# The graph attention of the next pass, with both norms behind it, computed in the tail of the current pass

### What does this kernel compute?

```python
h = tok(x)                                  # a table of 64 rows, one a token id
h = h + L0_attn(layernorm(h), edge_index)   # graph attention, 8 heads of 8
#   inside: softmax over allowed edges, values, @ Wo, + its own input, norm with gamma and beta
h = h + L0_ffn(layernorm(h))                # routed lattice, top 6 of 64
h = h + L1_attn(layernorm(h));  h = h + L1_ffn(layernorm(h))
h = h + L2_attn(layernorm(h));  h = h + L2_ffn(layernorm(h))
h = h + L3_attn(layernorm(h));  h = h + L3_ffn(layernorm(h))   # 8 experts, top 2
return h
```

### What was edited?

For the passes behind the first, the rest of the graph attention and the norm ahead of the lattice move into the pass before. The edge counts take the place of four `hold` products of the second layer's experts, and the weights follow there on VectorE. `graph_values` stands behind the attention of the last layer, `graph_divided` behind the norm that follows it, `graph_sums` ahead of the last expert norm's turn. The statistics and scaling of the graph norm stand between VectorE's copies of the hidden rows, and the lattice norm behind the last copy. The attention's output is a tile of its own (`ao`), and the projected output and the token's own row are summed in PSUM (two products into one group) rather than on VectorE. Several `hold` counts become smaller for these passes. The first pass runs the same functions at its start, and the last pass prepares nothing.

```diff
@@ GpSimd
+                def graph_rsqrt(ahead):
+                    for c in CH:
+                        pool.wait_ge(a0_var, (i + ahead) * A_PASS["a0_var"] + c + 1)
+                        nc.gpsimd.tensor_tensor(rstd[c][:, 0:2], st[c][:, 2, 0:2],
+                                                half[:, 0:1].to_broadcast([P, 2]), ALU.pow).then_inc(a0_rstd, 1)
...
+                if i + 1 < PASSES:
+                    graph_rsqrt(1)
@@ TensorE
-            def graph_rows(c):
+            def graph_edges(c):
 
                 for t in TILES:
                     for j in TILES:
-                        mm(bank(c, 3)[:, T + t * D:T + (t + 1) * D], allow[:, j, t * P:(t + 1) * P], hot[c][:, j, :],
-                           start=(j == 0), stop=(j == 1))
-                for t in TILES:
-                    last = mm(bank(c, 3)[:, t * P:(t + 1) * P], hotT[c][0:D, t * P:(t + 1) * P],
-                              tabs[:].rearrange("p a b -> p (a b)"))
-                last.then_inc(a0_rows, 1)
+                        last = mm(bank(c, 3)[:, T + t * D:T + (t + 1) * D], allow[:, j, t * P:(t + 1) * P], hot[c][:, j, :],
+                                  start=(j == 0), stop=(j == 1))
+                last.then_inc(a0_edges, 1)
+            def graph_values(ahead):
...
+            def graph_sums(ahead):
+
+                for c in CH:
+                    pe.wait_ge(a0_out, due(a0_out, c + 1, ahead))
+                    for t in TILES:
+                        last = turn(bank(c, 1)[0:D, t * P:(t + 1) * P], ao[c][:, t, :])
+                    last.then_inc(a0_outT_ps, 1)
+                for c in CH:
+                    for t in TILES:
+                        mm(bank(c, 0)[:, P + t * D:P + (t + 1) * D], hotT[c][0:D, t * P:(t + 1) * P], tabs[:, 0, :])
+                for c in CH:
+                    pe.wait_ge(a0_outT, due(a0_outT, c + 1, ahead))
+                    for t in TILES:
+                        mm(bank(c, 0)[:, t * D:(t + 1) * D], hotT[c][0:D, t * P:(t + 1) * P], tabs[:, 1, :],
+                           start=True, stop=False)
+                        last = mm(bank(c, 0)[:, t * D:(t + 1) * D], xT[c][0:D + 1, t * P:(t + 1) * P], w("L0_Wo"),
+                                  start=False, stop=True)
+                    last.then_inc(a0_sum_ps, 1)
...
+                    graph_values(0)
+                    hold(0, 3)
+                    graph_sums(0)
+                else:
+                    sequences_out()
 
                 n = TURN["L0_ffn_in"]
-                hold(0, 25)
+                hold(1, 25 if i == 0 else 4)
...
+                if i > 0:
+                    pe.wait_ge(closed, due(closed, 0))
                 project(TURN["L0_ffn_in"], xT, wide("L0_gate"))
...
-                hold(3, 4)
+                if i + 1 < PASSES:
+                    for c in CH:
+                        graph_edges(c)
+                else:
+                    hold(3, 4)
...
+                if i + 1 < PASSES:
+                    pe.wait_ge(a0_probs, due(a0_probs, 2, 1))
...
-                features("L3_qkv_in", xc, busy=25)
+                if i + 1 < PASSES:
+                    graph_values(1)
+                features("L3_qkv_in", xc, rest=0, busy=25 if i + 1 == PASSES else 3)
                 project(TURN["L3_qkv_in"], xT, wide("L3_wqkv"))
                 hold(0, 4)
+                if i + 1 < PASSES:
+                    pe.wait_ge(a0_out, due(a0_out, 2, 1))
...
-                features("L3_moe_in", [xd[c][:].rearrange("p t a d -> p t (a d)") for c in CH], P, busy=11)
-                project(TURN["L3_moe_in"], xT2, w("L3_router"), busy=2)
+                if i + 1 < PASSES:
+                    graph_sums(1)
+                features("L3_moe_in", [xd[c][:].rearrange("p t a d -> p t (a d)") for c in CH], P, rest=1, busy=11 if i + 1 == PASSES else 2)
+                project(TURN["L3_moe_in"], xT2, w("L3_router"), busy=2 if i + 1 == PASSES else 0)
                 for y in range(8):
                     t, j = y // 4, y % 4
                     for c in CH:
+                        if y == 0 and i + 1 < PASSES:
+                            pe.wait_ge(a0_sum, due(a0_sum, c + 1, 1))
@@ VectorE
+                def graph_sum(ahead):
+
+                    for c in CH:
+                        dve.wait_ge(a0_sum_ps, due(a0_sum_ps, c + 1, ahead))
+                        done(v.tensor_tensor(sq[c][:], tv(bank(c, 0)[:, P:2 * P]), bcast_heads(vecs[:, 1, :], 2), ALU.add))
+                        v.tensor_copy(xn[c][:], tv(bank(c, 0)[:, 0:P])).then_inc(a0_sum, 1)
...
+                if i + 1 < PASSES:
+                    graph_weights(1)
                 for c in CH:
                     for t in TILES:
                         dve.wait_ge(f2_y, due(f2_y, 2 * c + t + 1))
...
                     v.tensor_tensor(xc[c][:], x3[c][:], bcast(rstd[c][:, 0:2], D), ALU.mult).then_inc(rows_ready, 1)
-                for c in CH:
-                    dve.wait_ge(proj_ready, due(proj_ready, nth(6, c)))
+                if i + 1 < PASSES:
+                    graph_divided(1)
+                for c in CH:
+                    dve.wait_ge(proj_ready, due(proj_ready, nth(5, c)))
...
-                route(8, 8, 2)
+                if i + 1 < PASSES:
+                    graph_sum(1)
+                route(7, 8, 2)
...
                 for part in range(6):
+                    if i + 1 < PASSES:
+                        if part in (1, 2):
+                            graph_stats(1, part - 1)
+                        if part in (3, 4):
+                            graph_centred(part - 3)
+                        if part == 5:
+                            graph_scaled(1, 0)
                     dve.wait_ge(f4_turned, due(f4_turned, nth(part, 1)))
                     kw, wd = (P, 512) if part < 5 else (80, T)
                     v.tensor_copy(hidT[1][part][0:kw, :], bank(1, MOE_BANK[part % 3])[0:kw, 0:wd]).then_inc(f4_hT[1], 1)
+                if i + 1 < PASSES:
+                    graph_scaled(1, 1)
+                    statistics("L0_ffn_pre", h)
+                    normed("L0_ffn_pre", h, xd, ahead=1)
                 dve.wait_ge(f4_rows, due(f4_rows, 1))
```

More of the change, by code:

```diff
@@ L39 @@
 TURN = {n: i for i, n in enumerate([
-    "L0_attn_out", "L0_ffn_in", "L1_attn_in", "L1_ffn_in", "L2_attn_in", "L2_ffn_in",
+    "L0_ffn_in", "L1_attn_in", "L1_ffn_in", "L2_attn_in", "L2_ffn_in",
     "L3_attn_in", "L3_qkv_in", "L3_moe_in"])}
 NORM = {n: i for i, n in enumerate([
-    "L0_attn_post", "L0_ffn_pre", "L0_ffn_post", "L1_attn_pre", "L1_k", "L1_ffn_pre",
+    "L0_ffn_pre", "L0_ffn_post", "L1_attn_pre", "L1_k", "L1_ffn_pre",
     "L2_attn_pre", "L2_ffn_pre", "L3_attn_pre", "L3_ffn_pre", "L3_rms1", "L3_rms2"])}
@@ L53 @@
 A_PASS = {
-    "rstd_ready": 24, "l1_roped": 4, "l1_scales": 8, "a0_counts": 2, "a0_rows": 2, "a0_scores": 2,
-    "a0_probsT_ps": 2, "a0_avT_ps": 2, "a0_avT": 2, "a0_av": 2, "rows_turned": 18, "projection_ready": 18, "lattice_turned": 2 * 2 * LT,
+    "rstd_ready": 22, "l1_roped": 4, "l1_scales": 8, "a0_counts": 2, "a0_edges": 2, "a0_out": 2, "a0_outT_ps": 2, "a0_outT": 2, "a0_sum_ps": 2, "a0_sum": 2, "a0_var": 2, "a0_rstd": 2, "a0_scores": 2,
+    "a0_probsT_ps": 2, "a0_avT_ps": 2, "a0_avT": 2, "a0_av": 2, "rows_turned": 16, "projection_ready": 16, "lattice_turned": 2 * 2 * LT,
     "lattice_sum": 2 * 2 * LT, "lattice_p": 2, "lattice_p_turned": 1, "lattice_p_rows": 1, "lattice_p_stored": 16, "lattice_twice": 2,
@@ L233, in build @@
         gmax = sb2("gmax", [P, 16])
+        ao = sb2("ao", [P, 2, D])
         qa = pT
@@ L283, in build @@
         proj_ready = sem("projection_ready")
-        a0_counts, a0_rows, a0_pen, a0_scores, a0_max, a0_exp, a0_probs, a0_probsT_ps, a0_probsT, a0_avT_ps, a0_avT, a0_av = [
-            sem("a0_" + n) for n in ("counts", "rows", "pen", "scores", "max", "exp", "probs", "probsT_ps", "probsT", "avT_ps", "avT", "av")]
+        a0_counts, a0_edges, a0_pen, a0_scores, a0_max, a0_exp, a0_probs, a0_probsT_ps, a0_probsT, a0_avT_ps, a0_avT, a0_av = [
+            sem("a0_" + n) for n in ("counts", "edges", "pen", "scores", "max", "exp", "probs", "probsT_ps", "probsT", "avT_ps", "avT", "av")]
+        a0_out, a0_outT_ps, a0_outT, a0_sum_ps, a0_sum, a0_var, a0_rstd = [
+            sem("a0_" + n) for n in ("out", "outT_ps", "outT", "sum_ps", "sum", "var", "rstd")]
         shifted = sem("logits_shifted")
@@ L422, in add_turned @@
                     nc.gpsimd.tensor_tensor(att[c][:, t, :], att[c][:, t, :], qb[c], ALU.add).then_inc(q_roped, 1)
-                for n in ("L0_attn_post", "L0_ffn_pre", "L0_ffn_post", "L1_attn_pre", "L1_k", "L1_ffn_pre",
+                def graph_rsqrt(ahead):
[3 more added lines that the diff above has]
+                                                half[:, 0:1].to_broadcast([P, 2]), ALU.pow).then_inc(a0_rstd, 1)
+                if i == 0:
+                    graph_rsqrt(0)
```

(152 more changed lines are left out.)

4 lines of the change are left out of this document (2 added, 2 removed), and 2 rows, old and new, of the table A_PASS.

### What did one profiled run look like?

How to read it: one execution, slowest core, us unless ns; L and a number is a source line. 1 busy time by engine, 2 the same in 40 slices (tenths; PEclk the granted TensorE clock), 3 DMA queues, 4 the chain that set the end, 5 groups by cost and what they waited for, 6 DMA issues and landing times.

```text
span 1149.3 us, 20746 instructions
## 1 busy us (share of the span) xinstructions
PE 1059.2 (92%) x7951; PEld 757.5 (66%) x7951; DVE 770.1 (67%) x2902; ACT 519.6 (45%) x1394; POOL 152.0 (13%) x152
## 2 busy tenths in 40 slices
PE   5899899899899999899989989999989989989987
PEld 4767565677658666666657766666756866567764
DVE  7867688555577678665565778665565778844556
ACT  6714289222444259431452439631253428922244
POOL 1000340000001170000001044000100125000010
PEclk9999999999999999999999999999999999999999
DMA  8005000000001300000000500000000400000000
GB/s 228 2 1 116 1 1 2 1 1 1 1 6 40 76 1 2 1 1 1 1 1 6 116 1 1 1 1 1 1 1 6 106 11 1 1 1 1 1 1 5
DMA packets 6718, 21.46 MB, mean 19 GB/s; under 512 B 3474, under 2 KB 4307, under 8 KB 4828
## 3 DMA queue, kind: packets, MB, share of 16 engines
q1 hardware_dynamic: 6620, 20.15, 7.6%
HBM read 19.10 MB, written 1.05 MB: 18 GB/s over the span
## 4 chain that ended last, share of the span: by engine, by line
PE 63%; DVE 23%; ACT 6%; POOL 5%; issue 2%; DMA 1%; SPq 0%; POOLq 0%; DVEq 0%
PE ps L447 47%; PE ps L451 16%; POOL rstd L409 5%; DVE att L2054 2%; DVE parts L1521 2%; ACT pr L1198 2%; DVE qT L2054 1%; ACT pT L1133 1%; DVE xc L1968 1%; DVE mv L1525 1%; DVE xn L1560 1%; DVE att L1839 1%; DMA vecs<-in_vecs 1%; ACT prT L1188 1%; DVE mx L1700 1%
## 5 line engine op out<-in xcount | busy, mean ns | idle before, releaser
L447 PE MATMUL ps<-pack_early 128*128 128x128 f32 x1766 | 229.3, 280 | 0.2
L447 PEld LDWEIGHTS ps<-pack_early 128*128 128x128 f32 x1766 | 211.0, 193 | 11.9 <-issue 10.2
L409 POOL TENSOR_TENSOR rstd<-st,half 128x2 f32<-128x2 f32 x96 | 68.6, 728 | 903.2 <-DVE st L1528 780.8
L1172 ACT ACTIVATE pr<-ps,nb,exs 128x128 f32<-128x128 f32 (+1 forms) x256 | 126.9, 513 | 1.0 <-DVE nb L1628 1.0
L451 PE MATMUL ps<-pack_early,pr 128*128 128x128 f32 x536 | 79.2, 282 | 15.2 <-DVE pr L1638 7.4
L451 PEld LDWEIGHTS ps<-pack_early,pr 128*128 128x128 f32 x536 | 57.2, 141 | 42.5 <-DVE pr L1638 14.3
L1152 ACT ACTIVATE xT<-ps 64x256 f32<-64x256 f32 (+1 forms) x56 | 21.2, 379 | 136.3 <-PE ps L451 136.3
L1621 DVE TENSOR_REDUCE mx<-ps 128x2 f32<-128x256 f32 (+1 forms) x128 | 65.3, 552 | 15.6 <-PE ps L447 14.5
L447 PE MATMUL ps<-pack_late,xT 128*128 128x64 f32 (+4 forms) x288 | 67.3, 368 | 3.9 <-DVE sm L1847 3.7
L1638 DVE TENSOR_SCALAR pr<-pr,rr 128x128 f32<-128x128 f32 (+1 forms) x256 | 64.6, 317 | 2.3
L1243 ACT ACTIVATE zT<-ps 128x512 f32<-128x512 f32 x80 | 44.3, 595 | 39.4 <-PE ps L451 39.4
(11 more groups left out here) (335 smaller groups left out, 1974.3 us busy)
## 6 DMA issues: line engine op xcount, KB each, us to landing
att<-prob_by_expert SPq DMA_DIRECT2D x16, 512.0 KB, 7.9
qT<-prob_by_expert SPq DMA_DIRECT2D x8, 512.0 KB, 13.6
pack_late<-in_late SPq DMA_DIRECT2D x1, 2752.0 KB
pack_early<-in_early SPq DMA_DIRECT2D x1, 704.5 KB, 5.6
w<-in_late SPq DMA_DIRECT2D x2, 340.0 KB
pack_early<-in_early SPq DMA_DIRECT2D x1, 544.0 KB
att<-in_ids SPq DMA_DIRECT2D x1, 512.0 KB
prob_by_expert<-prT SPq DMA_DIRECT2D x4, 128.0 KB, 2.2
```

Source lines behind the costliest of these rows:

```text
L409: nc.gpsimd.tensor_tensor(rstd[c][:, 0:2], st[c][:, 2, 0:2], half[:, 0:1].to_broadcast([P, 2]), ALU.pow).then_inc(rstd_ready, 1)
L447: return nc.tensor.matmul(o, l, r, start=start, stop=stop, **k)
L1172: last = a(pr[c][:, 3 * P * e + at:3 * P * e + at + wd], bank(c, e)[:, at:at + wd], ACT.Exp, bias=nb[c][:, 2 * t + e:2 * t + e + 1], scale ...
```

### How fast was the old version?

| what | value |
|---|---|
| median of 3 runs | 1157.85 us (1152.86 to 1159.99) |
| profiled execution, time | 1151.06 us |
| profiled execution, span | 1149.3 us |
| TensorE busy | 1059.2 us (92%) |
| VectorE busy | 770.1 us (67%) |
| ScalarE busy | 519.6 us (45%) |
| GpSimd busy | 152.0 us (13%) |
| TensorE's granted clock, of full speed | 0.99 |

### Did it help?

Change in run time: -3.0%.

The changed kernel takes 1121.05 us (median of 4 runs, 1116.89 to 1123.26) against 1158.09 us before, a ratio of 0.9704 with a 95% interval of 0.9667 to 0.9741: faster by 37 us. The profiled executions are only 28.0 us apart (spans 1149.3 and 1121.3 us), because that of before was 7 us quicker than its median and that of the changed kernel 2 us slower than its own. The traces are compared with each other, and only ratios are taken from the medians.

A forecast was written before the change was run, and what follows sets the result against it. The prediction took one dependent chain, not the amount of work, to bound the kernel around the pass boundary. Each boundary saves 15.3 us less 0.5 charged; three times 14.8, or 44 us, off 1157.85 gives 1113 us, range 1104 to 1124.

The forecast's parts named there:

- The main cause: Pass boundary: one dependent chain, not the amount of work, binds; taking the walk out of three boundaries saves 15.3 us each.
- The second norm: Lattice norm before the row turn: took 3.0 us, now starts behind the last hidden-row copy, done about when TensorE comes.
- Hiding most of the moved work: Work moved into the pass before: must hide in places where engines have room or wait; only 0.5 us charged.
- the edge weights on VectorE: Graph attention's weights: go where the chain is 16.2 us of TensorE alone, so VectorE has room.
- Transposes, copies and values: Behind the last layer's attention: 4.9 us of work fits the 6.3 us TensorE waits for two norms, displacing fillers.
- The graph attention's division: Tail, on VectorE: will in part delay the projected rows taken next; covered with the sums by 0.5 us.
- Statistics and scaling between the copies of the hidden rows: Graph norm's work on VectorE in the tail: taken as free, since TensorE leads that chain.
- The charge of 0.5 us for division and sums: Each new tail: the division's delay of the projected rows and the sums together cost 0.5 us.
- The way to the other side: Each new tail: fewer fillers lower TensorE's clock, 16 us of work takes twice as long, about 1161 us; slower 0.02.
- keep its walk at no cost: Start of the first pass: it keeps the walk; the gain counts three boundaries only, with no added cost there.

### Why was the prediction right, and which term was off?

The forecast was 1113 us, with 1104 to 1124, and 1121.05 was measured. The gain is one dependent walk that left three pass boundaries, 45.3 us by the traces; costs that the forecast had at 1.5 us or at nothing took back 17.6 of them. That the time still lies inside the range is in part luck. These terms add to 27.7 us and the two profiled executions are 28.0 us apart, while the medians are 37 us apart; off 1158.09 the terms give about 1130, an estimate, and a second measurement of the same kernel gave 1129.22, with the kernel before at 1153.35 beside it.

Here the tail is the stretch from the last attention's division to the end of the last experts' hidden rows, the boundary the stretch from there to the lattice logits of the next pass, a filler a `hold` product that nothing reads, and a turn a transpose by TensorE.

**The main cause held.** The prediction took the pass boundary to be bound by one dependent walk through the graph attention, its projection and two norms, and expected 15.3 us less at each of three boundaries. The changed kernel's traces show 15.1: from the end of the experts' hidden rows to the lattice logits it went from 29.21 to 14.13 us, 45.3 us in all three. That it is the walk and not TensorE's load was shown by cutting the same fillers from the kernel before and moving nothing: as few products, boundaries of 31.0 to 31.3 us, and a ratio of 1.0088 (1.0049 to 1.0127), slower. With only the projection, the sums and the two norms put back at the start of each pass, the boundary was 24.7 to 26.2 us and the kernel took 1146.74 us.

**The second norm kept pace.** It was expected ready about when TensorE came for its rows. The turn of the sequences' output and the turn of the second lattice rows stand 1.33 us apart (348.14 and 349.47), with four fillers and the first rows between.

**Hiding most of the moved work held.** From the masked inputs of the experts ahead of the last layer (`L2`) to the last attention's division the changed kernel's first profiled run takes 38.31 to 38.32 us where the kernel before took 38.30, so the edge weights on VectorE are free there. In the second profiled run two of the three passes took 39.94 us, with the clock at its half level for 3.4 us behind the edge counts; the kernel before shows that in none of its four passes. Whether the edge counts bring it is not shown. Transposes, copies and values fit into the wait for two norms: division to normed rows is 5.91 us in both traces. The graph attention's division does not delay the projected rows (7.22 us from the attention's division to their first copy before, 7.22 to 7.23 after). Statistics and scaling between the copies of the hidden rows are free: the copies take 7.82 us in both.

**The charge of 0.5 us for division and sums is the term that was mis-sized.** The tail grew by 3.8, 4.3 and 4.1 us (45.78 to 49.60, 50.07 and 49.89), 12.2 us in all against 1.5 forecast. The division costs nothing; the sums cost it all. TensorE was expected to be waiting there while VectorE makes a norm. Instead the block of sums, sixteen products and turns in order ahead of the rows' turn, became the chain itself: from the end of the output projection to the second rows' turn the 3.2 us of before became 5.8. Putting the block back at the pass start, and the fillers that stood in its place, returned the tail to 45.76 us. With the sums made by products 128 columns wide in place of 64, and four fillers, the clock stayed up in two of three tails and the tail was 47.4 us. So at full clock the block costs 1.6 us in that form. If the narrow form costs the same at full clock, which no run shows, the half clock makes the other 2.2 to 2.7 us. The wide products without the fillers, at half clock for 10.2 us, gave tails of 49.25 to 49.58 us, 1.8 to 2.2 us more than with them.

**The way to the other side came true in kind, not in size.** The prediction named a fall of TensorE's clock in each new tail, 16 us of work at half speed, as the strongest way to a slower kernel, and held it unlikely. It happened in all three tails of both profiled runs, for 10.2 us each, and cost 1.8 to 2.7 us apiece by the differences above. A likely reason that it cost no more, argued from the trace: VectorE's rows for the last experts, 9.8 us before and 10.1 after in the first tail, pace the stretch behind the block. That the page before showed no low slice was no argument, for it showed the clock with the fillers in place: the kernel before with the fillers cut and nothing moved fell to half clock in each tail too. The Trainium skill, page "TensorE: Matmul & The Clock Gate", section "HAM oscillation — how this bites in real kernels", puts such falls down to waits in which TensorE idles. This case differs: by the profile TensorE was busy 4.60, 4.47 and 4.47 of the 4.60 us ahead of the three falls, and 4.34 of 4.60 us in the same place before the change, where no fall came. What brings the clock down behind this block stays open: wider products alone did not end the fall, four fillers alone shortened it, and both together ended it in two of three tails.

**The first pass was not unchanged.** The prediction let it keep its walk at no cost. From the graph attention's division to the lattice logits it took 10.42 us before and 15.78 and 14.27 us in the two profiled runs of the changed kernel: the same block stands ahead of 25 fillers, the clock fell there too, and the fillers took 8.22 and 7.30 us instead of 5.80, longer than the wait they fill. The fall is not all of it: with the wide products and no fall behind the block the same stretch took 12.58 us, and 13.39 with four fillers more.

**The account of the profiled pair:** 45.3 us less at boundaries, 12.2 more in tails, 5.4 more in the first pass's start, 3.0 less in the setup ahead of it, and 2.7 more between the lattice logits and the division of the attention ahead of the last layer's. That is all of the 28.0 us. The 3.0 and the 2.7 us are not put down to the change. The setup took 75.2 and 78.9 us in two runs of the changed kernel; and between lattice and that attention, where the change alters no work, the kernel before takes 144.2 to 147.5 us within one run and the changed kernel 145.5 to 150.3, with half-clock stretches at other places in each pass. Such spread, seen also in the 0.9704 of the first and the 0.9768 of the second measurement, is why the medians do not settle differences of half a per cent. No run has the narrow block in a tail at full clock.

### What carries over to other kernels?

A dependent walk that left a boundary was worth its whole length here, and the chain of waits before the change gave that length well (15.3 us forecast, 15.1 measured). Work that replaces fillers in an in-order queue has to be sized as work on the chain: add up its products against the wait at its new place, and look at the granted clock behind it, since fillers may be what kept it up: the kernel before with its fillers cut and nothing moved was 0.9% slower, with new half-clock stretches. Fillers counted for a wait at 2.4 GHz can outlast that wait when the clock falls (25 of them took 8.22 us instead of 5.80), so a fall ahead of them lengthens the wait as well.

### What did the runs show of the hardware that was not expected?

The granted clock fell from 2.4 to 1.2 GHz behind a stretch in which TensorE was busy 4.47 to 4.60 of 4.60 us, at the same place in three passes and in two runs of one kernel; TensorE's longest pause in the 10.2 us ahead of these falls was 0.74 us. In the kernel before with fillers cut, it fell behind a pause of about 2 us. Four fillers more shortened the low stretch from 10.2 to 6.8 us, wider products alone did not, and both together removed it in two of three tails. A filler took 0.23 us at 2.4 GHz (25 in 5.80 us), and the 25 took 8.22 us where part of them fell into a low stretch.
